# Where GpSimd asks for the tables of the later stages: ahead of the barrier, behind it, and at the end of the cross attention

## The chip, the cores and the metric

The kernel runs on one core of a Trainium2 chip. The time is the device time of one execution in microseconds (us), and the figure that counts is the median of several executions.

## The reference, cut to what matters

One token block, 1024 tokens of width 128: a gated cross attention over a masked context of 6404 rows, then a block with windowed self attention and a mixture of 32 experts, with a gate again.

```python
x = x + tanh(g_xattn) * xattn(layernorm(x), ctx, ctx, mask, Wq, bq, Wk, bk, Wv, bv, Wo, bo)
# xattn: 16 heads of 8; scores/sqrt(8), masked to -1e9, softmax over 6404, times v, times Wo
x = x + tanh(g_ffn) * ffn(layernorm(x), ...)
# ffn:
h = rmsnorm(x, attn_norm_w)
q, k, v = split(h @ qkv_w + qkv_b)            # 16 query heads, 4 key heads of 64
q, k = rope(q), rope(k)                       # sin and cos tables
y = softmax_with_sink(q @ k.T / 8, window=128, sink=attn_sink) @ v
x = x + (y @ proj_w + proj_b)
h2 = rmsnorm(x, ffn_norm_w)
top 4 of 32 experts from h2 @ gate_w + gate_b, weights by softmax
x = x + sum over experts of weight * ((silu(h2 @ Wg) * (h2 @ Wu)) @ Wdown)
```

## The kernel before

**Cross attention.** The context is cut into chunks of 126 rows; chunks that are fully masked are left out, which leaves n, and m = n - 1. The queries are cut into four blocks of 256. Pass one (`scores_one`, L264) takes scores with queries as rows to find each query's maximum; VectorE reduces them (`reduce_scores`, L281) and `close_stage` (L305 to L311) turns the maxima into three rows of negatives. These rows are stored into the query tile `q_all` by `store_maxima` (L251): half 0 by SyncE's queue, half 1 by GpSimd's. Pass two (`scores_two`, L945, then Exp on ScalarE, L1028, then `values`, L957) uses them. Stage 0 makes keys and values of the chunks, runs pass one of query block 0, and writes keys and values to scratch in HBM. Stages 1 to 3 run pass one of block s beside pass two of block s - 1; stage 4 has only pass two of block 3.

**Blocks.** Stage 0 is one program block, stages 1 to 4 are the next. All engines meet at the end of a block. In stage 0 GpSimd's part of each chunk is `body` (L472 to L483: `ones`, `prepare`, `keep_v`, `keep_k`), driven by the loop `each_chunk` (L485). Behind the loop it waits for `max_rows_ready` and stores the maxima (L486, L487).

**Loads of stages 1 to 4.** SyncE loads each chunk's keys for pass one (`k_one`, L840) and keys and values for pass two (`k_two`, L840; `v_two`, L843), with two buffers each. A load of a buffer is asked for when the chunk two before has left it (`s1_free`, `p_free`). TensorE takes a chunk's `k_two` and `v_two` with one wait on `kv_two_in0` or `kv_two_in1`. A chunk's `k_one` and `k_two` are 128 x 1008 bf16 each (0.258 MB), its `v_two` 126 x 288 f32 (0.145 MB), together 0.661 MB. SyncE's transfers are on queue q1, GpSimd's on q0.

**GpSimd in stages 1 to 4.** It first issues 35 DMAs in a row: 16 small ones (`wo`, `bv_col`, L880, L881), 14 of tables for the query and key part of the later attention (`norm_w`, `bqk`, `wvv`, `bvv`, `cs`, two halves each of `cos2` and `sin2`, four of `bq_two`, `sinks_in`, L883 to L896) and 5 for the projection and router (`wp`, `bp`, `norm2`, `wg`, `bg`, L901). Then it prepares `identb`, `band`, `bo`, `x0`, `sinks` and `neg_sinks` (L903 to L921) and, in stages 1 to 3, stores the maxima of its half as they come. By their shapes the 14 tables are 1.94 MB: 0.52 for `cs`, 1.05 for the halves of `cos2` and `sin2`, 0.13 each for `wvv` and `bvv`, 0.11 for the rest. The 5 of L901 are 0.69 MB, of which `wp` is 0.52.

**Who waits for them.** `norm_w`, `cs_in` and `two_in` are waited for in the block of the query and key projections, behind stage 4 and the output projection; `sink_in` by GpSimd itself ahead of L917; `in7` (L901's) by TensorE and VectorE ahead of L1517. The diff doesn't change a wait.

Of the kernel before, what the change touches and what calls it, by code (L numbers as in the profile page):

```python
# [36 lines left out]
P = 128  # L37
# [23 lines left out]
HF = 16  # L61
KV = 4
DH = 64
# [14 lines left out]
def head_of(g, half, jj):  # L78

    return NP * half + 2 * g + jj  # L80
# [8 lines left out]
def each_chunk(eng, m, body):  # L89

    def pairs(first):
        with eng.Fori(0, PAIRS) as pair:
            c = pair * 2 + first
            with eng.If(c < m):
                body(c, 0)
                with eng.If(c + 1 < m):
                    body(c + 1, 1)

    pairs(0)
    with eng.If(m > 2 * PAIRS):
        with eng.Fori(1, TURNS) as turn:
            with eng.If(turn * (2 * PAIRS) < m):
                pairs(turn * (2 * PAIRS))
# [14 lines left out]
def build(nc, a, out):  # L120
    with ExitStack() as root:
        def sb(name, shape, dt=F32, ctx=root):
            return ctx.enter_context(nc.sbuf_tensor(name, shape, dt))

        def sem(name):
            return root.enter_context(nc.semaphore(name))
# [17 lines left out]
        norm_w = sb("norm_w", [P, D])  # L144
        bqk = sb("bqk", [P, HF + KV])
        wvv = sb("wvv", [P, KV * DH])
        bvv = sb("bvv", [P, KV * DH])
        cs = sb("cs", [P, S])
        cos2 = sb("cos2", [P, S])
        sin2 = sb("sin2", [P, S])  # L150
        bq_two = sb("bq_two", [P, 2, HF])
        sinks_in = sb("sinks_in", [P, HF])
        sinks = sb("sinks", [P, HF])
        wp = sb("wp", [P, HF * DH // P, D])
        bp = sb("bp", [P, D])
        norm2 = sb("norm2", [P, D])
        wg = sb("wg", [P, NE])
        bg = sb("bg", [P, NE])
# [5 lines left out]
        in5, cs_in, sink_in, in7, two_in = (sem(n) for n in ("in5", "cs_in", "sink_in", "in7", "two_in"))  # L164
# [39 lines left out]
        with ExitStack() as cross:  # L204
# [42 lines left out]
            def store_maxima(eng, stage, half):  # L247

                for j in range(3):
                    r = ROWS * half + ROW_MAX + j  # L250
                    eng.dma_start(q_all[r:r + 1, :, QB * stage:QB * stage + QB],  # L251
                                  neg_p[NP * half:NP * half + NP, j, :]).then_inc(max_rows_in[half], 16)
# [62 lines left out]
            with ExitStack() as ph:  # L315
# [83 lines left out]
                def _(pool):  # L399
# [53 lines left out]
                    def keep_k(c, s):  # L453
# [3 lines left out]
                                              ).then_inc(last_copied, 1)  # L457

                    _, m = counts(pool)
                    pool.wait_ge(bias_cleared, 3)  # L460
                    for c in range(2):
# [21 lines left out]
                        keep_k(c + 1, 1 - s)  # L483

                    each_chunk(pool, m, body)  # L485
                    pool.wait_ge(max_rows_ready, 1)  # L486
                    store_maxima(pool, 0, 1)  # L487
                    pool.wait_ge(copied, 1)
# [150 lines left out]
                def _(act):  # L639
# [37 lines left out]
                    def take_v(c, s):  # L677
# [9 lines left out]
                        last.then_inc(v_ready, 1)  # L687

                    _, m = counts(act)
                    for c in range(2):  # L690
                        take_v(c, c)
# [124 lines left out]
            with ExitStack() as ph:  # L816
# [55 lines left out]
                @block.gpsimd  # L872
                def _(pool):


                    for g in range(NG):
                        for half in range(2):
                            r = 2 * DK * (2 * g + half)
                            heads = slice(DK * head_of(g, half, 0), DK * head_of(g, half, 0) + 2 * DK)
                            pool.dma_start(wo[r:r + 2 * DK, :], a["WoT"][heads, :]).then_inc(wo_in, 16)  # L880
                            pool.dma_start(bv_col[r:r + 2 * DK, :], a["bv"][heads].rearrange("(d o) -> d o", o=1)  # L881
                                           ).then_inc(wo_in, 16)
                    pool.dma_start(norm_w[:, :], a["attn_norm_w"].partition_broadcast(P)).then_inc(in5, 16)  # L883
                    for dst, src in ((bqk[:, :], a["bqk"]), (wvv[:, :], a["wvv"]),
                                     (bvv[:, :], a["bvv"].partition_broadcast(P)), (cs[:, :], a["cs"])):
                        pool.dma_start(dst, src).then_inc(cs_in, 16)

                    for half in range(2):
                        r = slice(DH * half, DH * half + DH)
                        pool.dma_start(cos2[r, :], a["cs"][0:DH, :]).then_inc(two_in, 16)  # L890
                        pool.dma_start(sin2[r, :], a["cs"][DH:P, :]).then_inc(two_in, 16)
                        for part in range(2):
                            pool.dma_start(bq_two[r, part, :],
                                           a["bqk"][DH * part:DH * part + DH, half:half + HF]
                                           ).then_inc(two_in, 16)
                    pool.dma_start(sinks_in[:, :], a["sink"].partition_broadcast(P)).then_inc(sink_in, 16)  # L896
                    for dst, src in ((wp[:, :, :], a["proj_w"]),
                                     (bp[:, :], a["proj_b"].partition_broadcast(P)),
                                     (norm2[:, :], a["ffn_norm_w"].partition_broadcast(P)),
                                     (wg[:, :], a["gate_w"]), (bg[:, :], a["gate_b"].partition_broadcast(P))):  # L900
                        pool.dma_start(dst, src).then_inc(in7, 16)  # L901

                    nc.gpsimd.tensor_copy(identb[:, :], ident)  # L903
                    for first in range(2):
                        for j in range(2):
                            nc.gpsimd.tensor_copy(band[:, first, j, :, :].rearrange("p k c -> p (k c)"),
                                                  const[:, C_BAND:C_BAND + 256]).then_inc(prepared, 1)
                    pool.wait_ge(prepared, 4)
                    for j in range(2):
                        nc.gpsimd.memset(band[:, 0, j, 0, :], NEG)  # L910
                    nc.gpsimd.tensor_scalar(bo[:, :], bo[:, :], tanhs[:, 0:1], None, ALU.mult).then_inc(prepared, 1)
                    pool.wait_ge(prepared, 5)
                    nc.gpsimd.tensor_tensor(x0[:, :, :], x0[:, :, :],
                                            bo[:, :].unsqueeze(1).broadcast_to([P, NT, D]), ALU.add)
                    pool.wait_ge(sink_in, 16)

                    nc.gpsimd.tensor_copy(sinks[:, :].rearrange("p (g h n) -> p g h n", h=2, n=2),  # L917
                                          sinks_in[:, :].rearrange("p (g n h) -> p g h n", h=2, n=2)
                                          ).then_inc(prepared, 1)
                    pool.wait_ge(prepared, 6)  # L920
                    nc.gpsimd.tensor_scalar(neg_sinks[:, :], sinks[:, :], -1.0, None, ALU.mult).then_inc(prepared, 1)  # L921
                    for stage in range(1, NB):
                        pool.wait_ge(max_rows_ready, stage + 1)
                        store_maxima(pool, stage, 1)
                    pool.wait_ge(max_rows_in[1], NB * 48)
                    pool.wait_ge(prepared, 7)

# [964 lines left out]
```

## Time and profile before

| What | us |
| --- | --- |
| median of 3 runs | 763.9 (762.66 to 764.37) |
| the profiled execution | 761.24 |
| its span | 759.4 |
| stage 0, to VectorE's last reduction | 0 to 110.7 |
| stages 1 to 4 (first load to the copy of the last sums) | 113.0 to 379.9 |
| TensorE busy | 590.0 (78% of the span) |
| VectorE busy | 469.8 (62%) |
| mean granted TensorE clock | 0.914 of full |

The profile is one execution, recorded on the chip. Its span runs from the first to the last instruction; 1.84 us of the execution's time lie outside it. A row of a timeline gives the start, the length, the engine, the line and the work, and in brackets how long the engine had been idle and what ended that. The engine names are PE (TensorE), PEld (its weight loads), DVE (VectorE), ACT (ScalarE), POOL (GpSimd) and SP (SyncE); a q behind a name is its sequencer or queue.

### The profile page before, as it was taken

Reading aid. Unit: us, or ns where it says so; the run is one execution under the profiler, and the core shown is the slowest. Engines: PE = TensorE matmul, PEld = TensorE weight load, DVE = VectorE, ACT = ScalarE, POOL = GpSimd, SP = SyncE. Lnnn points to the kernel's source line nnn. Section 1 sums busy time; section 2 is a strip of 40 time slices with the busy share of each in tenths; the row PEclk is TensorE's granted clock in tenths of the full one; section 3 lists DMA queues with packets and bytes.
Section 4 is the critical chain, followed back from the end, with each engine's and each line's share of the span. In section 5 each row is a group of like instructions: output and inputs, shape, how many; then the busy total and the mean of one; then the engine's idle time right before and its main releaser. Section 6 shows DMA issues by size and latency. Waiting matters only on the chain. (4 is left out here: it accounts for less than half of the span.)

```text
span 759.4 us, 16918 instructions
## 1 busy us (share of the span) xinstructions
PE 590.0 (78%) x5236; PEld 373.7 (49%) x5256; DVE 469.8 (62%) x765; ACT 388.9 (51%) x924; POOL 294.7 (39%) x325
## 2 busy tenths in 40 slices
PE   3588826687688688677636978999998759999995
PEld 1455513343344344222225755555557638888884
DVE  5167775587688688400076777777773446666665
ACT  1255514475577477567711125656562236666662
POOL 4557629100000000000004464444443138888882
PEclk9599967798999899899976998999999779999998
DMA  5563208340442243123230000000000045556540
GB/s 118 127 181 89 84 27 201 116 117 25 116 130 70 73 127 118 28 61 85 64 69 1 0 1 1 1 1 1 2 1 1 1 165 186 171 175 185 165 134 28
DMA packets 50139, 61.70 MB, mean 81 GB/s; under 512 B 15696, under 2 KB 43930, under 8 KB 50090
## 3 DMA queue, kind: packets, MB, share of 16 engines
q1 hardware_dynamic: 47658, 57.56, 25.9%
q0 software_dynamic: 1952, 2.74, 1.7%
q10 hardware_dynamic: 480, 0.79, 0.4%
q8 instruction: 26, 0.43, 0.2%
q14 instruction: 23, 0.19, 0.1%
HBM read 54.04 MB, written 6.93 MB: 80 GB/s over the span
## 5 line engine op out<-in xcount | busy, mean ns | idle before, releaser
L281 DVE TENSOR_REDUCE mx<-ps 128x8 f32<-128x1008 f32 x160 | 186.3, 1205 | 74.8 <-PE ps L264 74.8
L1028 ACT ACTIVATE probs<-ps 126x512 f32<-126x512 f32 x320 | 171.7, 595 | 104.5 <-PE ps L945 100.2
L957 PE MATMUL ps<-probs,v_two 126*18 126x256 f32 x1152 | 94.4, 401 | 23.4 <-ACT probs L1028 23.3
L1737 POOL TENSOR_TENSOR scaled<-silu,c_rows 128x512 f32<-128x512 f32 x64 | 82.8, 1296 | 35.4 <-DMA c_rows<-expert_weight_scratch 18.0
L945 PE MATMUL ps<-q_all,k_two 64*126 64x256 bf16 x576 | 64.3, 309 | 38.0 <-DMA v_two<-v_scratch 22.1
L1402 POOL TENSOR_TENSOR pn<-pw,recips 128x1024 f32<-128x1024 f32 x32 | 60.6, 1894 | 64.5 <-DVE recips L1431 64.5
L1377 ACT ACTIVATE pw<-ps,neg_m 128x256 f32<-128x256 f32 x128 | 59.0, 473 | 48.5 <-DVE neg_m L1417 48.5
L251 POOL DMA_DIRECT2D q_all<-neg_p x12 | 6.5, 549 | 188.2 <-DVE neg_p L311 188.2
L945 PEld LDWEIGHTS ps<-q_all,k_two 64*126 64x126 bf16 x576 | 29.2, 138 | 85.1 <-ACT probs L1028 47.3
L1700 ACT ACTIVATE silu<-ps 128x512 f32<-128x512 f32 x64 | 38.3, 599 | 51.1 <-PE ps L1464 46.8
L1756 DVE TENSOR_TENSOR ps<-scaled,ps 128x512 f32<-128x512 f32 x64 | 44.6, 696 | 31.1 <-POOL scaled L1737 31.1
L1415 DVE TENSOR_REDUCE neg<-ps 128x4 f32<-128x1024 f32 x32 | 39.2, 1225 | 26.7 <-PE ps L1332 26.7
L1770 DVE TENSOR_TENSOR a_low<-ps,a_high 128x512 fp32r<-128x512 f32 x64 | 44.3, 692 | 17.2 <-ACT a_high L1720 17.1
L1462 PE MATMUL ps<-h_high,w_high 128*128 128x512 f32 x128 | 51.5, 403 | 0.9 <-ACT silu L1700 0.9
L1463 PE MATMUL ps<-h_high,w_low 128*128 128x512 f32 x128 | 51.2, 400 | 0.0
L1464 PE MATMUL ps<-h_low,w_high 128*128 128x512 f32 x128 | 51.2, 400 | 0.0
L957 PEld LDWEIGHTS ps<-probs,v_two 126*18 126x18 f32 x1152 | 19.6, 97 | 57.3 <-ACT probs L1028 47.4
L264 PE MATMUL ps<-k_one,q_all 64*128 64x126 bf16 x864 | 44.9, 226 | 0.0
L1346 PE MATMUL ps<-const,pn 128*128 128x128 f32 x256 | 36.5, 287 | 8.7 <-POOL pn L1402 8.0
L1105 DVE RECIPROCAL recip<-ps 128x16 f32<-128x16 f32 x8 | 2.0, 255 | 66.0 <-PE ps L1079 65.7
L1438 DVE COPY pt<-ps 128x1024 f32<-128x1024 f32 x32 | 38.7, 1210 | 3.6 <-PE ps L1346 3.4
L1346 PEld LDWEIGHTS ps<-const,pn 128*128 128x128 f32 x256 | 28.8, 145 | 20.5 <-POOL pn L1402 20.3
(236 smaller groups left out, 1107.0 us busy)
## 6 DMA issues: line engine op xcount, KB each, us to landing
c_rows<-expert_weight_scratch SPq DMA_DIRECT2D x32, 512.0 KB, 3.9
k_two<-k_scratch SPq DMA_DIRECT2D x36, 252.0 KB
k_one<-k_scratch SPq DMA_DIRECT2D x27, 252.0 KB, 2.7
v_two<-v_scratch SPq DMA_DIRECT2D x36, 141.8 KB
w_raw<-in_W_up SPq DMA_DIRECT2D x32, 128.0 KB, 3.0
k_scratch<-k_out SPq DMA_DIRECT2D x10, 252.0 KB, 2.1
w_raw<-in_W_down SPq DMA_DIRECT2D x32, 64.0 KB, 3.2
v_scratch<-vv SPq DMA_DIRECT2D x11, 141.8 KB
```

What stands on the lines that cost most here:

```text
L264: last = nc.tensor.matmul(ps[:, S1 + 2 * (g % 2) + half, col:col + KC], q_all[r, 2 * g + jj, q:q + P], k_tile(r, 2 * g + jj), start=True, ...
L281: nc.vector.tensor_reduce(mx[:, s, :, 2 * g:2 * g + 2, :].rearrange("p a n t -> p a (n t)"), ps[:, b:b + 2, 0:4 * KC].rearrange("p b (n k) ...
L945: last = nc.tensor.matmul(ps[0:KC, s2_bank(stage, g, b), QB * jj:QB * jj + QB], k_tile(r, 2 * g + jj), q_all[r, 2 * g + jj, q2:q2 + QB], s ...
L957: last = nc.tensor.matmul(ps[32 * j:32 * j + VW, AC, QB * (g % 2):QB * (g % 2) + QB], v_tile(slice(v, v + VW)), probs[:, g % 2, j, :], sta ...
L1028: nc.scalar.activation(probs[:, g % 2, 2 * b:2 * b + 2, :].rearrange("k h q -> k (h q)"), ps[0:KC, s2_bank(stage, g, b), :], ACT.Exp).then ...
L1346: last = nc.tensor.transpose(ps[:, 4 + j // 2, c:c + P], pn[:, k % 2, j, P * kt:P * kt + P], ident)
L1377: last = nc.scalar.activation(pw[:, m % 2, j, :], ps[:, 2 * (m % 2) + j // 2, 256 * (j % 2):256 * (j % 2) + 256], ACT.Exp, bias=neg_m[:, t ...
L1402: nc.gpsimd.tensor_tensor(pn[:, m % 2, :, :], pw[:, m % 2, :, :], recips[:, m % 2, :].unsqueeze(2).broadcast_to([P, 4, 2 * P]), ALU.mult). ...
L1462: nc.tensor.matmul(bank, w_high[:, s, w], a_h, start=start, stop=False, skip_group_check=True)
L1463: nc.tensor.matmul(bank, w_low[:, s, w], a_h, start=False, stop=False, skip_group_check=True)
L1464: nc.tensor.matmul(bank, w_high[:, s, w], a_l, start=False, stop=True, skip_group_check=True).then_inc(signal, 1)
L1737: nc.gpsimd.tensor_tensor(scaled[:, n, :], silu[:, n, :], c_rows[:, s, 512 * n:512 * n + 512], ALU.mult).then_inc(scaled_ready, 1)
```

## The change

The 14 table DMAs go from the second block, where they stood behind the 16 small ones, to the first block: behind GpSimd's loop over the chunks and ahead of its wait for the maxima. The 5 of the projection and router go behind the maxima of stage 3, so they are issued at the start of stage 4. GpSimd's `identb` and what follows come 19 DMAs earlier.

```diff
@@ first block, GpSimd @@
                     each_chunk(pool, m, body)
+
+                    pool.dma_start(norm_w[:, :], a["attn_norm_w"].partition_broadcast(P)).then_inc(in5, 16)
+                    for dst, src in ((bqk[:, :], a["bqk"]), (wvv[:, :], a["wvv"]),
+                                     (bvv[:, :], a["bvv"].partition_broadcast(P)), (cs[:, :], a["cs"])):
+                        pool.dma_start(dst, src).then_inc(cs_in, 16)
+
+                    for half in range(2):
+                        r = slice(DH * half, DH * half + DH)
+                        pool.dma_start(cos2[r, :], a["cs"][0:DH, :]).then_inc(two_in, 16)
+                        pool.dma_start(sin2[r, :], a["cs"][DH:P, :]).then_inc(two_in, 16)
+                        for part in range(2):
+                            pool.dma_start(bq_two[r, part, :],
+                                           a["bqk"][DH * part:DH * part + DH, half:half + HF]
+                                           ).then_inc(two_in, 16)
+                    pool.dma_start(sinks_in[:, :], a["sink"].partition_broadcast(P)).then_inc(sink_in, 16)
                     pool.wait_ge(max_rows_ready, 1)
                     store_maxima(pool, 0, 1)
                     pool.wait_ge(copied, 1)
@@ second block, GpSimd @@
-                    pool.dma_start(norm_w[:, :], a["attn_norm_w"].partition_broadcast(P)).then_inc(in5, 16)
...
-                    pool.dma_start(sinks_in[:, :], a["sink"].partition_broadcast(P)).then_inc(sink_in, 16)
-                    for dst, src in ((wp[:, :, :], a["proj_w"]),
...
-                        pool.dma_start(dst, src).then_inc(in7, 16)
-
                     nc.gpsimd.tensor_copy(identb[:, :], ident)
...
                     for stage in range(1, NB):
                         pool.wait_ge(max_rows_ready, stage + 1)
                         store_maxima(pool, stage, 1)
+                    for dst, src in ((wp[:, :, :], a["proj_w"]),
+                                     (bp[:, :], a["proj_b"].partition_broadcast(P)),
+                                     (norm2[:, :], a["ffn_norm_w"].partition_broadcast(P)),
+                                     (wg[:, :], a["gate_w"]), (bg[:, :], a["gate_b"].partition_broadcast(P))):
+                        pool.dma_start(dst, src).then_inc(in7, 16)
+
```

On GpSimd, from the last branch of the loop of stage 0 to the end of the first block, there stood before (`L251` is the store of the maxima, `L315` the block's end):

```order
L103 COMPARE_AND_BRANCH
L102 UNCONDITIONAL_BRANCH
L251 DMA q_all<-neg_p 1x8x256 x3
L315 UNCONDITIONAL_BRANCH
L872 UNCONDITIONAL_BRANCH
```

and now stands:

```order
L102 UNCONDITIONAL_BRANCH
L487 DMA norm_w<-in_attn_norm_w 128x128
L490 DMA bqk<-in_bqk 128x20
L490 DMA wvv<-in_wvv 128x256
L490 DMA bvv<-in_bvv 128x256
L490 DMA cs<-in_cs 128x1024
...
L497 DMA bq_two<-in_bqk 64x16 x2
L500 DMA sinks_in<-in_sink 128x16
L251 DMA q_all<-neg_p 1x8x256 x3
L315 UNCONDITIONAL_BRANCH
```

The 14 table DMAs moved in between the loop and the store of the maxima. At the other end, on GpSimd in the second block, its last work of stages 1 to 3 stood before as:

```order
L913 TENSOR_TENSOR x<-x,bo 128x1024
L917 COPY sinks<-sinks_in 128x16
L921 TENSOR_SCALAR neg_sinks<-sinks 128x16
L251 DMA q_all<-neg_p 1x8x256 x9
L816 UNCONDITIONAL_BRANCH
```

and now as:

```order
L916 TENSOR_SCALAR neg_sinks<-sinks 128x16
L251 DMA q_all<-neg_p 1x8x256 x9
L924 DMA wp<-in_proj_w 128x1024
L924 DMA bp<-in_proj_b 128x128
L924 DMA norm<-in_ffn_norm_w 128x128
L924 DMA wg<-in_gate_w 128x32
L924 DMA bg<-in_gate_b 128x32
L831 UNCONDITIONAL_BRANCH
```

The 5 DMAs of the projection and router moved behind the nine stores of the maxima, of which the last three belong to stage 3.

## Rows read from the trace of the kernel before

**Rows 1.** The page, part 1: busy time (share of the span), instructions.

```profile
PE 590.0 (78%) x5236; PEld 373.7 (49%) x5256; DVE 469.8 (62%) x765; ACT 388.9 (51%) x924; POOL 294.7 (39%) x325
```

**Rows 2.** Waits, 94 to 142 us: total us, times, longest us.

```profile
PE ps L945 <- DMA v_two<-v_scratch: 15.8, 2, 8.3
```

**Rows 3.** Timeline, 94 to 142 us: start, length, engine, line, work, [idle before <-releaser].

```profile
110.52 0.19 DVE L288 TENSOR_TENSOR run_max<-run_max,mx 128x32 f32<-128x32 f32 x1
...
130.03 0.63 PE L957 MATMUL ps<-probs,v_two 126*18 126x256 f32 x8 [0.39 <-ACT probs L1028]
...
138.19 0.68 PE L945 MATMUL ps<-q_all,k_two 64*126 64x256 bf16 x4 [7.54 <-DMA v_two<-v_scratch]
```

**Rows 4.** Timeline of SyncE's issues, 92 to 420 us.

```profile
112.96 0.38 SPq L840 DMA_DIRECT2D k_one<-k_scratch  x1
...
126.39 0.35 SPq L843 DMA_DIRECT2D v_two<-v_scratch  x1
130.57 0.34 SPq L840 DMA_DIRECT2D k_one<-k_scratch  x1
...
146.06 0.34 SPq L840 DMA_DIRECT2D k_one<-k_scratch  x1
...
207.00 0.34 SPq L840 DMA_DIRECT2D k_one<-k_scratch  x1
...
212.83 0.34 SPq L840 DMA_DIRECT2D k_one<-k_scratch  x1
...
271.00 0.34 SPq L840 DMA_DIRECT2D k_one<-k_scratch  x1
...
276.81 0.34 SPq L840 DMA_DIRECT2D k_one<-k_scratch  x1
```

**Rows 5.** Timeline of GpSimd, 94 to 420 us.

```profile
95.98 1.03 POOL L456 COPY k_last<-k_out 128x1008 bf16<-128x1008 bf16 x1 [2.08 <-ACT k_out L675]
106.34 1.81 POOL L251 DMA_DIRECT2D q_all<-neg_p  x3 [9.34 <-DVE neg_p L311]
...
119.19 0.58 POOL L883 DMA_DIRECT2D norm_w<-in_attn_norm_w  x1
...
126.59 0.60 POOL L901 DMA_DIRECT2D wp<-in_proj_w  x1
```

**Rows 6.** DMA view, 126 to 131 us: queue, kind: packets, MB, share of 16 engines.

```profile
q0 software_dynamic: 346, 0.86, 90.5%
q1 hardware_dynamic: 70, 0.13, 12.7%
```

**Rows 7.** Stretches: us, PE, PEld, DVE, ACT, POOL busy, PEclk, DMA share, GB/s.

```profile
97.00:105.00 8.00, 2.63 (x44) 1.57 (x46) 6.21 (x11) 0.80 (x2) 0.01 (x1) 0.68 0.09 32
...
126.00:131.00 5.00, 4.12 (x68) 1.95 (x68) 4.55 (x5) 3.83 (x8) 4.97 (x12) 1.00 1.04 201
...
136.00:141.00 5.00, 2.55 (x28) 1.70 (x32) 1.50 (x2) 1.81 (x4) 0.00 (x0) 0.50 0.40 114
320.00:322.00 2.00, 1.69 (x16) 0.15 (x8) 0.00 (x0) 0.86 (x2) 0.00 (x0) 0.56 0.70 198
```

**Rows 8.** DMA view of the run: issuer, count, KB each, median us to landing.

```profile
cs<-in_cs POOLq DMA_DIRECT2D x1, 512.0 KB, 7.7
...
wp<-in_proj_w POOLq DMA_DIRECT2D x1, 512.0 KB, 9.2
```

**Rows 9.** Timeline, 312 to 332 us, the start of the last stage.

```profile
316.93 1.54 POOL L251 DMA_DIRECT2D q_all<-neg_p  x3 [65.04 <-DVE neg_p L311]
...
319.33 0.36 SPq L840 DMA_DIRECT2D k_two<-k_scratch  x1
...
319.88 0.35 SPq L843 DMA_DIRECT2D v_two<-v_scratch  x1
...
323.36 0.65 PE L945 MATMUL ps<-q_all,k_two 64*126 64x256 bf16 x8 [1.43 <-ACT oacc L1042]
```

**Rows 10.** Timeline of TensorE, 178 to 186 us.

```profile
183.71 0.59 PE L296 MATMUL ps<-const,run_max 128*16 128x128 f32 x2 [3.51 <-issue]
```

More of the change, by code:

```diff
@@ L882, in _ @@
                                            ).then_inc(wo_in, 16)
-                    pool.dma_start(norm_w[:, :], a["attn_norm_w"].partition_broadcast(P)).then_inc(in5, 16)
[L884 to L895, printed above, removed]
-                    pool.dma_start(sinks_in[:, :], a["sink"].partition_broadcast(P)).then_inc(sink_in, 16)
-                    for dst, src in ((wp[:, :, :], a["proj_w"]),
-                                     (bp[:, :], a["proj_b"].partition_broadcast(P)),
-                                     (norm2[:, :], a["ffn_norm_w"].partition_broadcast(P)),
-                                     (wg[:, :], a["gate_w"]), (bg[:, :], a["gate_b"].partition_broadcast(P))):
-                        pool.dma_start(dst, src).then_inc(in7, 16)
                     nc.gpsimd.tensor_copy(identb[:, :], ident)
```

## The prediction

> **What bounds the kernel now.** I began with the page's busy times: TensorE is busy for 590.0 us of a span of 759.4 [rows 1], so no engine is full, and what a change is worth must be read from the place it touches. The change touches transfers only. Everything it moves is asked for by GpSimd and used hundreds of microseconds later, so the tables themselves are waited for by nobody on the path, before or after. What can matter is who shares the DMA engines with them. The second view is therefore the list of waits around the place where they are issued now. It has one large entry: TensorE's second-pass scores waited twice, 15.8 us in all, for `v_two` [rows 2]. One of the two is the first chunk of stage 1, whose load can't be earlier than the barrier. The other is the third chunk: TensorE ends the second chunk's values at about 130.7 and starts again at 138.19, after 7.54 us of idle time ended by `v_two` [rows 3]. Both attention passes, the reductions and the exponentials stand still with it, and stages 1 to 4 follow each other with no slack that could swallow it, so this stall is on the path.
>
> **Why it stalls.** The third chunk's `v_two` was asked for at 126.39 [rows 4] and used at 138.19 [rows 3], 11.8 us later. GpSimd had issued the 14 tables from 119.19 to 126.59 and the five others behind them, to about 129.2 [rows 5]. From 126 to 131 us the 16 engines were full (share 1.04, 201 GB/s) [rows 7]; GpSimd's queue q0 had 90.5% of them and SyncE's q1 12.7%, 0.13 MB [rows 6]. So the chunk's 0.661 MB stood behind 2.6 MB of tables (1.94 + 0.69). The single `cs` took 7.7 us to land and `wp` 9.2 [rows 8].
>
> **What the stall costs.** A stage is its own template. SyncE asks for the fourth chunk when TensorE has left the second, and for the fifth when it has left the third, so the distance between these two issues is the third chunk's time. In stage 1 it is 146.06 - 130.57 = 15.49 us, in stage 2 212.83 - 207.00 = 5.83, in stage 3 276.81 - 271.00 = 5.81 [rows 4]. The third chunk of stage 1 thus costs **9.7 us** more than its twins. 7.5 of it are the idle time [rows 3]; the other 2.2 are the granted clock, 1.00 in 126 to 131 us and 0.50 (1.2 GHz) in 136 to 141, after TensorE had stood idle [rows 7]. The twins run the same instructions with the same loads, and no table beside them.
>
> **Part one, the 14 tables behind the loop.** GpSimd's last work in the loop ends at 97.01, and it then sits for 9.34 us until the maxima are ready at 106.34 [rows 5]. The 14 issues took 126.59 - 119.19 = 7.40 us; set at 97.0 they end at 104.4, which leaves 1.9 us before the store of the maxima. If they slip beyond that, the store (1.81 us, ending now at 108.15) still has until 110.71, when VectorE ends the block [rows 3, 5]: 2.6 us more, 4.5 in all. The transfers: from 97 to 105 us the engines are nearly idle (share 0.09, 32 GB/s) [rows 7]. At the 201 GB/s that they made of these tables [rows 7], 1.94 MB takes 9.7 us, so an estimate of their end is 97.0 + 1.3 to start + 9.7 = 108; by another bound the last issue at 104.4 plus the 7.7 of `cs` under full load is 112.1. The first load of stage 1 is asked for at 112.96 [rows 4]. Both are ahead of it. SyncE's and GpSimd's stores of the maxima come into the tail and may land later; they are needed only when the first chunk is there, over 4 us behind. GpSimd's wait at the end of its loop, an instruction fetch, isn't in the trace; the nearest row is TensorE's 3.51 us with nothing to wait for behind the loop of stage 1 [rows 10], so between 0 and 3.5 us, which the 4.5 cover. I take **0** for this part, with 0 to 2 us as bounds (the tail of the tables beside the first loads).
>
> **GpSimd's own work in stage 1** (`identb` to `neg_sinks`) starts 19 issues earlier. Nobody waits for it in stages 1 to 3, before or after, and it runs on no queue: nothing. With the tables gone, only the 16 small DMAs remain on q0 in stage 1.
>
> **What is late next in stage 1.** With the third chunk's loads alone on the engines, TensorE waits for nothing there, as in stages 2 and 3. So the whole of the 9.7 us comes off.
>
> **Part two, the five DMAs in stage 4.** They follow the store of the maxima, which starts at 316.93 and takes 1.54 us [rows 9], so they are issued from 318.5 to 321. SyncE asks for the first chunk's `k_two` at 319.33 and its `v_two` at 319.88, and TensorE uses them at 323.36, where its wait was ended by ScalarE's copy and not by them [rows 9]. Here a cover is thin. From 320 to 322 us the engines moved 198 GB/s [rows 7], 0.40 MB, which is just that chunk (0.258 + 0.145), so its data was there at about 322.0 and had 0 to 1.4 us to spare, by how long its signal took. Now 0.69 MB are asked for just ahead of it or among it. If all of it goes first, as q0 did in [rows 6], the chunk comes 0.69 / 0.20 = 3.4 us later, and TensorE starts 2.0 to 3.4 us late. If only `wp` goes first, 2.6 us, and 1.2 to 2.6 late. I take **2.0 us**, near to [rows 6] but with the later four small DMAs behind the chunk, and 0.7 to 3.4 as bounds. The second chunk's load is used about 6 us later and is covered.
>
> One rule speaks to this. In [rows 6] q0, which had begun first, kept seven times q1's share. The Trainium skill (DMA: Bandwidth & Descriptors, Queues, rings and completion order) says that each DMA engine takes turns between the queues that have work, a packet at a time. By it the chunk would have half of the engines at once, its 0.40 MB would take 4.1 us and not 2.0, and less the 1.4 to spare the loss is 0.7 us, for a time 1.3 us below my forecast. The trace doesn't agree with that rule for 126 to 131 us.
>
> **The sum.** -9.7 + 0 + 2.0 = **-7.7 us**. The profiled execution took 761.24 us, 759.4 of span and 1.84 around it, so it would take 753.5. The median of the runs is 2.7 above that execution; the same step from it gives 763.9 - 7.7 = **756.2 us**.
>
> **The rivals.**
> 1. Stage 4 pays little or nothing, because the chunk's packets take turns with `wp` or its signal had all of 1.4 us to spare. For it: the five are small beside the 1.94 MB, and are issued only 0.8 us ahead of `k_two`. Against it: [rows 6]. -9.7 + 0 to 0.7: 754.2 to 754.9, 754.5.
> 2. The gain is half lost at the barrier. GpSimd's list starts or runs late, so the tables still move when the first loads are asked for, 2 us, and stage 4 pays its 3.4: -9.7 + 2 + 3.4 = -4.3, 759.6. For it: GpSimd issues beside VectorE's reductions, and its wait behind the loop is unknown. Against it: 4.5 us of room, and at 119 to 127 us it issued beside the same reductions at 0.53 us each.
> 3. Slower: GpSimd's list is what the barrier waits for. The place is the end of the first block, where the store of its half of the maxima is queued behind the 14 issues. At 2.5 times the price, 1.32 us an issue, the list ends at 115.5, the store at 117.3, and the first load, 2.25 us behind the end of the block's work (112.96 - 110.71), is asked for at 119.6, 6.6 us late; the tables' tail gives 3 more and stage 4 3.4: -9.7 + 13.0 = +3.3, 767.2. It decides the sign from about twice the price. The Trainium skill (SBUF — State Buffer) has a rule for it: VectorE in a mode with two ports locks GpSimd out of writing descriptors. Against it: the work beside it is nearly all the reduction that also ran beside the list before.
> 4. The change doesn't remove the stall: the third chunk's wait is something else, as an instruction fetch of the first turn of the loop. Then 763.9 + 2.0 = 765.9. Against it: the twins in stages 2 and 3, and q1's 12.7% [rows 4, 6].
> 5. The fetch of 3.51 us in stage 1 [rows 10] falls elsewhere with the new timing and goes: 752.7.
>
> **How the numbers follow.** Chances: forecast 0.55, rival 1 0.22, rival 2 0.10, rival 3 0.05, rival 4 0.05, rival 5 0.03. The likeliest is the forecast, 756.2. A range of 752.5 to 760.5 takes in the forecast with its bounds, the rivals 1, 2 and 5, and leaves 3 and 4 out, a tenth, and with the fringe of the spread between runs (1.7 us in the three) some 0.15. What the measurement can tell from no change is about 0.2%, 1.5 us. Faster by more than that: 0.55 + 0.22 + 0.03 + 0.09 of rival 2 = 0.89. Within it: 0.01 of rival 2 and 0.02 of rival 4 = 0.03. Slower: rival 3 and the rest of 4 = 0.08.
>
> **What would show each step.** Right: GpSimd's 14 issues between 97 and 105 us, DMA traffic there and almost none from 109 to 113; the first load of stage 1 still at about 113.0; the waits of stage 1 with only one entry for `v_two`; the distance from the fourth chunk's issue to the fifth's down from 15.5 to 5.8 us; the clock at 1.00 through the third chunk; in stage 4 TensorE's first second-pass scores ended by `v_two` and some 2 us late against the store of the maxima (6.4 us behind it before [rows 9]). Wrong: a store of the maxima by GpSimd well behind SyncE's, a first load more than 1 us later against VectorE's last reduction, a third chunk that still takes over 8 us, or a stage 4 that starts over 4 us late.

## The result and the profile after

| | before | changed | change |
| --- | --- | --- | --- |
| median of 8 runs each | 761.98 us | 756.85 us | -5.1 us |
| ratio | | 0.9941 | 95% interval 0.9918 to 0.9963, so -2.8 to -6.2 us |
| the profiled execution | 761.24 us | 756.29 us | -4.95 us |
| its span | 759.4 us | 754.5 us | -4.9 us |

The prediction was 756.2 us, 7.7 below the kernel before. The changed kernel is faster, and its time lies in the range, but the gain is 4.5 us by the ratio, some three fifths of what was forecast. That the time itself is only 0.7 us off is in part luck: the forecast started from 763.9 us, the median of three runs, and the median of all eight is 761.98; from there the same step gives 754.3. The page's busy times answer to [rows 1]: the work is the same.

```profile
PE 588.3 (78%) x5236; PEld 373.4 (49%) x5256; DVE 469.0 (62%) x765; ACT 388.7 (52%) x924; POOL 294.2 (39%) x325
```

**The stall of the third chunk is gone, and with it all of its 9.7 us.** SyncE's issues in the changed kernel, to be set beside [rows 4] (`L855` and `L858` are the loads):

```profile
106.60 2.24 SPq L251 DMA_DIRECT2D q_all<-neg_p  x3
115.20 0.38 SPq L855 DMA_DIRECT2D k_one<-k_scratch  x1
...
129.05 0.35 SPq L858 DMA_DIRECT2D v_two<-v_scratch  x1
133.42 0.34 SPq L855 DMA_DIRECT2D k_one<-k_scratch  x1
...
139.25 0.34 SPq L855 DMA_DIRECT2D k_one<-k_scratch  x1
...
198.83 0.34 SPq L855 DMA_DIRECT2D k_one<-k_scratch  x1
...
204.65 0.34 SPq L855 DMA_DIRECT2D k_one<-k_scratch  x1
...
308.13 2.06 SPq L251 DMA_DIRECT2D q_all<-neg_p  x3
```

From the fourth chunk's load at 133.42 to the fifth's at 139.25 it is 5.83 us, where it was 15.49; the twin in stage 2 (198.83 to 204.65) takes 5.82. The queue view of 126 to 131 us [rows 6] now has q1 alone, 0.59 MB where it had 0.13, and the clock stays at 1.00 where it had been at 0.50 behind the stall [rows 7]:

```profile
q1 hardware_dynamic: 351, 0.59, 39.3%
```

```profile
97.00:105.00 8.00, 2.75 (x35) 1.25 (x34) 6.33 (x9) 1.34 (x2) 7.97 (x15) 0.59 0.75 175
126.00:131.00 5.00, 4.15 (x80) 2.14 (x74) 3.86 (x6) 3.66 (x7) 0.90 (x3) 1.00 0.39 117
136.00:141.00 5.00, 4.15 (x80) 2.28 (x79) 4.24 (x5) 3.78 (x8) 0.00 (x0) 1.00 0.25 66
```

The first row shows where the 14 tables went: from 97 to 105 us the engines are at 0.75 of their time where they were at 0.09. GpSimd issued them from 97.58 to 105.2, and its store of the maxima still followed at once on VectorE's last operation on them (106.86, 0.29 us behind it):

```profile
97.58 0.76 POOL L487 DMA_DIRECT2D norm_w<-in_attn_norm_w  x1
...
104.57 0.61 POOL L500 DMA_DIRECT2D sinks_in<-in_sink  x1
106.86 1.56 POOL L251 DMA_DIRECT2D q_all<-neg_p  x3 [1.68 <-DVE neg_p L311]
```

**The first loss: the barrier behind stage 0.** VectorE's last work of the block, and the first things of the next one, in the changed kernel (all engines, 94 to 142 us):

```profile
111.07 0.19 DVE L288 TENSOR_TENSOR run_max<-run_max,mx 128x32 f32<-128x32 f32 x1
113.72 0.53 POOL L895 DMA_DIRECT2D wo<-in_WoT  x1 [5.29 <-POOLq L315]
...
114.62 0.27 DVE L1051 MEMSET zeros<- 128x256 uint32 x1 [3.36 <-issue]
...
115.20 0.38 SPq L855 DMA_DIRECT2D k_one<-k_scratch  x1
...
120.29 0.69 PE L946 MATMUL ps<-q_all,k_two 64*126 64x256 bf16 x4 [10.83 <-DMA v_two<-v_scratch]
```

VectorE ends at 111.26 and SyncE's first load of stage 1 follows at 115.20, 3.94 us later. Before it was 110.71 and 112.96 [rows 3, 4], 2.25 us. So 1.69 us are lost, though no packet moves from 111 to 113 us and hardly a byte up to 116 (3 GB/s). The instructions at the block's end (L315) tell who held it. First the kernel before, then the changed one (least, median and greatest time in ns of the one instruction, then its start in us):

```profile
L315 POOLq DRAIN  x1: 2014/2014/2014, 107.4 to 107.4; - x1
...
L315 DVEq DRAIN  x1: 232/232/232, 110.5 to 110.5; - x1
L315 SPq EVENT_SEMAPHORE  x1: 17/17/17, 110.9 to 110.9; - x1
```

```profile
L315 POOLq DRAIN  x1: 5097/5097/5097, 107.9 to 107.9; - x1
...
L315 DVEq DRAIN  x1: 230/230/230, 111.1 to 111.1; - x1
L315 SPq EVENT_SEMAPHORE  x1: 17/17/17, 113.2 to 113.2; - x1
```

GpSimd's DRAIN at the block's end took 2.01 us and ended at 109.4, ahead of VectorE's. In the changed kernel it takes 5.10 us and ends at 113.0; VectorE has been ready since 111.3, and SyncE passes at 113.2. Ahead of this DRAIN stand the three stores of the maxima, on the queue of the tables. Their time from issue to landing, before and after:

```profile
DMA to landing us min/median/max: 1.6/1.6/2.0
```

```profile
DMA to landing us min/median/max: 3.6/4.2/4.3
```

Landing here is the arrival of a transfer's completion signal. The last packet of q0 in this block moved at 110.5; the signal of GpSimd's last store, issued at 107.92, came at 112.24, and the DRAIN ended 0.75 us behind it. Before, the last signal came at 109.21 and the DRAIN ended at 109.39.

**The second loss: the start of stage 4.** The five DMAs of the projection and router (`L924`) and TensorE's first second-pass scores there, to be set beside [rows 9]:

```profile
309.88 0.58 POOL L924 DMA_DIRECT2D wp<-in_proj_w  x1
...
310.79 0.36 SPq L855 DMA_DIRECT2D k_two<-k_scratch  x1
...
311.35 0.35 SPq L858 DMA_DIRECT2D v_two<-v_scratch  x1
...
312.05 0.53 POOL L924 DMA_DIRECT2D bg<-in_gate_b  x1
...
317.53 0.72 PEld L946 LDWEIGHTS ps<-q_all,k_two 64*126 64x126 bf16 x8 [3.22 <-issue]
```

TensorE stood idle for 4.11 us, until `v_two` was there; before it was 1.43 us, ended by ScalarE's copy. From SyncE's store of the maxima to these scores it was 323.36 - 316.67 = 6.69 us and is 317.53 - 308.13 = 9.40. From there to the load of the third chunk (330.12 before, 324.73 after) it was 6.76 us and is 7.20, with a granted clock of 0.57 over the chunk where it was 0.75. Together 3.15 us. Only the first part, 2.7 us, can be laid to the five: in the seven kernels below that don't wait for `v_two` here, the second distance is anything from 6.9 to 7.4 us. The queues of 312 to 314 us look like [rows 6]:

```profile
q0 software_dynamic: 114, 0.37, 89.4%
q1 hardware_dynamic: 46, 0.09, 15.2%
```

The sum of the three, -9.66 + 1.69 + 3.15 = -4.82 us, comes to the difference of the spans, -4.9. That it does so to 0.1 us is luck: the stretches between moved by up to 1.2 us each, in both directions (the first store of the maxima is 0.55 later, stage 2 is 1.2 shorter), and these happen to cancel.

### The profile page after: what moved, and what is told of

The parts are those of the page before. It is cut to its first block and busy times, and to the rows that moved or that the text cites. A ratio compares the mean times of both kernels' runs of the same rounds, so it can differ in the third digit from the quotient of the medians.

```text
span 754.5 us, 16918 instructions
## 1 busy us (share of the span) xinstructions
PE 588.3 (78%) x5236; PEld 373.4 (49%) x5256; DVE 469.0 (62%) x765; ACT 388.7 (52%) x924; POOL 294.2 (39%) x325
## 5 line engine op out<-in xcount | busy, mean ns | idle before, releaser
L251 POOL DMA_DIRECT2D q_all<-neg_p x12 | 6.2, 519 | 180.0 <-DVE neg_p L311 180.0
```

## The experiments

All ran beside the kernel before, on the same chip. The third column is VectorE's last work of the first block to SyncE's first load of stage 1, the fourth the distance of [rows 4] for the third chunk, the fifth TensorE's wait for `v_two` at the start of stage 4.

| Kernel | GpSimd's DRAIN, us | to first load | third chunk | stage 4 | ratio to before (95%) |
| --- | --- | --- | --- | --- | --- |
| before | 2.01 | 2.25 | 15.5 | none | 1 |
| changed | 5.10 | 3.94 | 5.8 | 4.1 | 0.9941 (0.9918 to 0.9963) |
| c_changed_again | 5.56 | 4.40 | 5.8 | 4.2 | 0.9942 (0.9918 to 0.9966) |
| e1_tables_only | 5.16 | 4.00 | 5.9 | none | 0.9904 (0.9870 to 0.9937) |
| e2_five_only | 1.99 | 2.25 | 11.5 | 3.6 | 1.0017 (0.9996 to 1.0037) |
| e3_scalar_queue | 5.79 | 4.66 | 5.8 | none | 0.9919 (0.9893 to 0.9945) |
| e4_14_small | 2.27 | 2.25 | 12.9 | none | one run only, 760.62 us |
| e5_part_behind_loop | 1.97 | 2.25 | 5.8 | none | 0.9879 (0.9849 to 0.9908) |
| e6_all_in_stage_2 | 2.04 | 2.25 | 5.8 | none | 0.9896 (0.9865 to 0.9928) |
| e7_one_more_cs | 8.53 | 7.46 | 5.8 | 3.5 | 0.9986 (0.9968 to 1.0004) |
| e8_five_later | 5.40 | 4.23 | 6.3 | none | 0.9898 (0.9863 to 0.9934) |
| e9_stores_by_sync | 0.46 | 3.59 | 5.3 | none | 0.9923 (0.9900 to 0.9945) |

**One part at a time.** e1_tables_only leaves the five where they stood:

```diff
--- changed
+++ e1_tables_only (second block, GpSimd)
+                    for dst, src in ((wp[:, :, :], a["proj_w"]),
...
+                        pool.dma_start(dst, src).then_inc(in7, 16)
+
                     nc.gpsimd.tensor_copy(identb[:, :], ident)
...
                         store_maxima(pool, stage, 1)
-                    for dst, src in ((wp[:, :, :], a["proj_w"]),
...
-                        pool.dma_start(dst, src).then_inc(in7, 16)
```

> The 14 tables behind GpSimd's loop as in the changed kernel; the five of the projection and router (0.69 MB) where they stood before, ahead of identb. Theory: the changed kernel gained 9.7 us in the third chunk of stage 1, lost 1.7 at the first barrier (GpSimd's DRAIN 5.10 us against 2.01) and 3.2 at the start of stage 4. Here the five are issued at about 121.5 to 124, when the loads of the first two chunks have landed and those of the third are not asked for before 127.9, so nobody waits for them: stage 4 starts as before, with no wait for v_two, and the time is 9.7 - 1.7 = 8.0 us below the kernel before. Rival (the five weigh nothing in stage 4, their start there was late for another cause): about 5 us below, as the changed kernel. Rival 2 (any table in stage 1 delays the third chunk): a wait of 2 us or more for v_two at the third chunk, 6 us below or less.

Measured: 756.07 us against 762.11, by the ratio 7.3 us below the kernel before (4.8 to 9.9). The third chunk is free (5.93 us, with 0.3 us of wait for `v_two`), the barrier costs what it cost in the changed kernel, and stage 4 starts without a wait. So the five do no harm in stage 1 once the 14 are out of the way, and the wait in stage 4 was theirs.

e2_five_only does the opposite; the 14 stay in the second block:

```diff
--- changed
+++ e2_five_only
@@ first block, GpSimd @@
                     each_chunk(pool, m, body)
-
-                    pool.dma_start(norm_w[:, :], a["attn_norm_w"].partition_broadcast(P)).then_inc(in5, 16)
...
-                    pool.dma_start(sinks_in[:, :], a["sink"].partition_broadcast(P)).then_inc(sink_in, 16)
                     pool.wait_ge(max_rows_ready, 1)
@@ second block, GpSimd @@
+                    pool.dma_start(norm_w[:, :], a["attn_norm_w"].partition_broadcast(P)).then_inc(in5, 16)
...
+                    pool.dma_start(sinks_in[:, :], a["sink"].partition_broadcast(P)).then_inc(sink_in, 16)
                     nc.gpsimd.tensor_copy(identb[:, :], ident)
```

> Only the five of the projection and router go to stage 4; the 14 tables stand in the second block as before. Theory: the third chunk of stage 1 now stands behind 1.94 MB and not 2.63, so its stall shrinks from 7.5 us by 0.69 / 0.20 = 3.4 to about 4, the first barrier costs what it did (DRAIN near 2.0 us), and stage 4 starts 3.2 us late: within 1 us of the kernel before. Rival (the queue of the tables doesn't set the stall): the stall stays at 7.5 us and the time is 3 us above the kernel before.

Measured: 762.78 us against 762.11, no change that can be told. With 1.94 MB ahead and not 2.63, the wait for `v_two` at the third chunk is 4.7 us where it was 7.5, and stage 4 waits 3.6: the two cancel, as the theory had it. The 7.5 is one profile, though. e4_14_small (below) has the same second block as the kernel before, and there the same wait was 5.9 us and the distance 12.9 and not 15.5. Over the whole of stage 1, from its first load to its store of the maxima, the two took 73.7 and 72.4 us, e2_five_only 69.2, and the nine kernels without the 14 tables in stage 1 63.8 to 65.2, 64.3 in the mean. Against this mean the tables and the five cost stage 1 8 to 9.4 us, and the tables alone 4.9. The queues between 126 and 131 us in e2_five_only:

```profile
q0 software_dynamic: 344, 0.90, 85.8%
q1 hardware_dynamic: 96, 0.19, 16.5%
```

**What holds the barrier.** e3_scalar_queue takes the tables away from GpSimd and keeps their bytes at the same place:

```diff
--- e1_tables_only
+++ e3_scalar_queue (first block)
@@ ScalarE @@
                     act.wait_ge(tanh_ready, 1)
+                    act.dma_start(norm_w[:, :], a["attn_norm_w"].partition_broadcast(P)).then_inc(in5, 16)
...
+                    act.dma_start(sinks_in[:, :], a["sink"].partition_broadcast(P)).then_inc(sink_in, 16)
@@ GpSimd @@
                     each_chunk(pool, m, body)
-                    pool.dma_start(norm_w[:, :], a["attn_norm_w"].partition_broadcast(P)).then_inc(in5, 16)
...
-                    pool.dma_start(sinks_in[:, :], a["sink"].partition_broadcast(P)).then_inc(sink_in, 16)
```

> As e1_tables_only, but the 14 tables are asked for by ScalarE's queue in the first block, behind the tanh at 98.4, while ScalarE has nothing to do; GpSimd issues only its three stores there. Theory (what holds the barrier is GpSimd's DRAIN, which waits for what GpSimd itself has in flight): DRAIN back at about 2 us, first load of stage 1 2.25 us behind VectorE's last work and not 3.9, 1.7 us faster than e1_tables_only, 9.7 us below the kernel before. Rival (the barrier is held because the engines are busy with any tables, as by an instruction fetch behind them): DRAIN or the barrier as long as in e1_tables_only, 8.0 us below.

The theory failed here, in its first form. GpSimd issues three stores of 4 KB and nothing else, and its DRAIN is the longest of all but one:

```profile
L315 POOLq DRAIN  x1: 5789/5789/5789, 106.3 to 106.3; - x1
```

```profile
DMA to landing us min/median/max: 4.8/4.9/5.4
```

The stores took 4.9 us to land, where they took 1.6 before: ScalarE's queue had the engines (1.02 of their time from 105 to 107 us), and the stores' being on another queue didn't help them. The time is 6.2 us below the kernel before, no better than e1_tables_only.

e4_14_small is the other half of the question, 14 issues with no bytes to speak of:

```diff
--- before
+++ e4_14_small (first block, GpSimd)
                     each_chunk(pool, m, body)
+                    for i in range(14):
+                        pool.dma_start(spare[:, i, :], a["gate_w"][:, 0:8]).then_inc(spare_in, 16)
                     pool.wait_ge(max_rows_ready, 1)
```

> The kernel before with 14 more DMAs of 4 KB each (8 columns of the router's weights into a spare tile) behind GpSimd's loop, where the changed kernel issues the tables. Theory (the DRAIN lasts until the bytes have moved): the small ones are done by 107, the DRAIN is near the 2.0 us of the kernel before and the first load of stage 1 comes 2.25 us behind VectorE's last work. Rival (the DRAIN's length goes by the number of DMAs that GpSimd has issued): it is near the 5.1 us of the changed kernel though hardly a byte moves.

```profile
L315 POOLq DRAIN  x1: 2269/2269/2269, 107.9 to 107.9; - x1
```

2.27 us, and the first load 2.25 behind VectorE. The number of issues isn't it. From here on the theory read: the DRAIN lasts until the last of GpSimd's own stores has landed, and these land late while others' bytes fill the engines. e7_one_more_cs gives it a dose:

```diff
--- changed
+++ e7_one_more_cs (first block, GpSimd)
                     each_chunk(pool, m, body)
+                    pool.dma_start(spare[:, :], a["cs"]).then_inc(spare_in, 16)
```

> The changed kernel with cs asked for once more, into a spare tile, ahead of the 14 tables behind GpSimd's loop: 0.52 MB more, 15 issues. Theory (GpSimd's DRAIN lasts until its stores of the maxima have landed, and they stand behind the table bytes): bytes cost 1 us per 0.20 MB, so the DRAIN is 2.6 us longer than the changed kernel's 5.1 to 5.6, near 7.9, the first load of stage 1 comes 2.6 us later, and the time is 2.6 us above the changed kernel, some 2 us below the kernel before. Rival (the DRAIN has one long value once tables are in flight, whatever their size): DRAIN at 5 to 5.6 us and the changed kernel's time.

```profile
L315 POOLq DRAIN  x1: 8532/8532/8532, 107.3 to 107.3; - x1
```

```profile
DMA to landing us min/median/max: 4.9/5.7/7.8
```

0.52 MB more make the DRAIN 3.0 to 3.4 us longer than in the two profiles of the changed kernel (5.10 and 5.56), and the first load comes 3.1 to 3.5 later. The time is 1.1 us below the kernel before (2.4 below to 0.3 above), 3.3 above the changed kernel by the ratios. The forecast was 2.6; the dose works, at 1 us per 0.16 MB.

e9_stores_by_sync takes away the stores too:

```diff
--- e3_scalar_queue
+++ e9_stores_by_sync (first block)
@@ GpSimd @@
-                    pool.wait_ge(max_rows_ready, 1)
-                    store_maxima(pool, 0, 1)
@@ SyncE @@
                     store_maxima(sp, 0, 0)
+                    store_maxima(sp, 0, 1)
```

(The moved stores have a semaphore of their own, and the waits for them were changed to it; this isn't shown.)

> As e3_scalar_queue (the 14 tables by ScalarE's queue, the five where they stood before), but SyncE's queue makes both halves' stores of the maxima of stage 0, on a semaphore of its own, so GpSimd issues no DMA behind its loop. Theory (the DRAIN waits for GpSimd's own transfers alone, and only an engine with such a DRAIN holds the barrier): the same bytes move at the same time, yet GpSimd's DRAIN at the block's end is under 0.5 us, the first load of stage 1 comes 2.3 us behind the block's last work (SyncE's six stores, near 110, or VectorE's), against 4.7 in e3_scalar_queue: 2 us below e3_scalar_queue, some 9 below the kernel before. The stores land later than TensorE needs them by no more than the first chunk's loads. Rival (the barrier is held by the bytes in flight, whoever asked for them, or by an instruction fetch): the first load still comes over 4 us behind.

```profile
L325 POOLq DRAIN  x1: 464/464/464, 97.6 to 97.6; - x1
...
L325 DVEq DRAIN  x1: 230/230/230, 111.5 to 111.5; - x1
...
L325 SPq DRAIN  x1: 13/13/13, 113.0 to 113.0; - x1
L325 SPq EVENT_SEMAPHORE  x1: 17/17/17, 113.2 to 113.2; - x1
```

GpSimd's DRAIN is 0.46 us and out of the way. But the first load still comes 3.6 us behind VectorE: SyncE's six stores take 4.68 us to issue, it is ready at 113.0, and now it is the last. The forecast of some 9 us missed this; measured are 5.9 below (4.2 to 7.6). That GpSimd's DRAIN is short with nothing of its own in flight fits the theory and isn't proof of it, since here it ran at 97.6, before ScalarE asked for the first table at 98.80. The better proof is in the other eleven profiles, of which four have no table behind the loop, one has 0.85 MB and six have 1.94 or more: in each the DRAIN ends 0.2 to 0.8 us behind the landing of GpSimd's last store, whether that comes 1.6 or 7.8 us behind its issue.

**What the best place is worth.** e5_part_behind_loop keeps behind the loop what the engines can move before the stores, 0.85 MB, and puts the rest between the loads of stage 2:

```diff
--- changed
+++ e5_part_behind_loop (GpSimd)
@@ first block @@
-                    for half in range(2):
-                        r = slice(DH * half, DH * half + DH)
...
-                    pool.dma_start(sinks_in[:, :], a["sink"].partition_broadcast(P)).then_inc(sink_in, 16)
@@ second block @@
+                    pool.dma_start(sinks_in[:, :], a["sink"].partition_broadcast(P)).then_inc(sink_in, 16)
                     nc.gpsimd.tensor_copy(identb[:, :], ident)
...
                     for stage in range(1, NB):
+                        if stage == 2:
+                            for c, load in enumerate((lambda: load_half(0), lambda: load_half(1), load_wp, load_rest)):
+                                pool.wait_ge(stage_sems[2]["s1_free"], 4 * (c + 2) + 2 + S1_START)
+                                load()
                         pool.wait_ge(max_rows_ready, stage + 1)
                         store_maxima(pool, stage, 1)
```

(`load_half(half)` issues the half's `cos2`, `sin2` and two `bq_two`; `load_rest` the four behind `wp`.)

> Only norm_w, bqk, wvv, bvv and cs (0.85 MB of the 1.94) stay behind GpSimd's loop. The halves of cos2, sin2 and bq_two, wp, and the last four are asked for in stage 2, one group a chunk, each when the chunk's loads have landed (a wait on s1_free half a chunk behind them). Theory, as the runs so far have shaped it: GpSimd's DRAIN lasts until the last of its three stores of the maxima has landed, and they land late only while table bytes still move. 0.85 MB / 0.20 is 4.3 us, done by 103, ahead of the stores: DRAIN back at 2 to 2.3 us, first load of stage 1 2.25 us behind VectorE, no wait at the third chunk, no late start of stage 4: 9.7 us below the kernel before, 1.7 + 3.2 = 4.9 below the changed kernel. Rival (any table behind the loop lengthens the DRAIN): DRAIN over 4 us, 8.0 below. Rival 2 (the groups in stage 2 make waits for v_two there): less by these waits.

e6_all_in_stage_2 has six such groups in stage 2 (`norm_w` to `bvv`; `cs`; the two halves; `wp`; the last four) and no table behind the loop:

> No table behind the loop: all of them in stage 2, six groups of at most 0.54 MB, one a chunk, each half a chunk behind the chunk's loads (sinks_in alone stays in front). Theory: no transfer meets a wait that matters; DRAIN at 2.0 us, no stall at the third chunk of stage 1, stage 4 clean: 9.7 us below the kernel before, as e5_part_behind_loop. Rival (bytes cost the same wherever they go, since the chunks' loads have little room): each group delays its next chunk by 1 us or more, gain 4 us or less.

Both came out as the theory had it. In e5_part_behind_loop GpSimd's DRAIN and the landing of its stores are those of the kernel before, and stage 4 is clean:

```profile
L315 POOLq DRAIN  x1: 1973/1973/1973, 107.3 to 107.3; - x1
```

```profile
DMA to landing us min/median/max: 1.6/1.6/1.6
```

```profile
313.89 0.65 PE L952 MATMUL ps<-q_all,k_two 64*126 64x256 bf16 x8 [1.41 <-ACT oacc L1049]
```

Medians 752.81 and 753.52 us against 761.83 for the kernel before and 757.37 for the changed kernel, run beside them. By the ratios e5_part_behind_loop is 9.2 us below the kernel before (7.0 to 11.5), e6_all_in_stage_2 7.9 (5.5 to 10.3); the difference between the two is inside their intervals. The groups of 0.17 to 0.54 MB between the chunks' loads made one wait of 0.2 us in stage 2. e5_part_behind_loop beats both kernels: its interval doesn't touch those of the changed kernel. Its waits count on at least six chunks, which the input here has; for other masks they would have to be bound to the number of chunks.

e8_five_later leaves the 14 as in the changed kernel and holds the five back inside stage 4:

```diff
--- changed
+++ e8_five_later (second block, GpSimd, behind the maxima of stage 3)
+                    pool.wait_ge(stage_sems[NB]["p_free"], 6 + P_START)
+                    pool.dma_start(wp[:, :, :], a["proj_w"]).then_inc(in7, 16)
+                    pool.wait_ge(stage_sems[NB]["p_free"], 10 + P_START)
-                    for dst, src in ((wp[:, :, :], a["proj_w"]),
-                                     (bp[:, :], a["proj_b"].partition_broadcast(P)),
+                    for dst, src in ((bp[:, :], a["proj_b"].partition_broadcast(P)),
```

> The changed kernel with the five of the projection and router held back in stage 4: wp half a chunk behind the loads of the third chunk, the other four a chunk later (waits on p_free). Theory: stage 4 starts as before, with at most 1 to 2 us of wait for v_two, the barrier stays as in the changed kernel: 3.2 us below the changed kernel, 8.0 below the kernel before. Rival (TensorE's late start of stage 4 isn't from the five): as the changed kernel.

7.8 us below the kernel before (5.0 to 10.4), and TensorE's start of stage 4 ended by ScalarE's copy, 1.43 us idle, as before. Its interval and the changed kernel's overlap, so the times alone don't show the 3.2 us that were expected between them; the profile shows the wait gone.

c_changed_again was the changed kernel beside these three:

> The changed kernel once more, as the yardstick of the next three, which run beside it. From the first comparison: 4.5 to 5.1 us below the kernel before; in the profile a DRAIN of GpSimd near 5 us at the end of the first block, and TensorE 3 to 4 us late for v_two at the start of stage 4.

4.4 us below, DRAIN 5.56 us, 4.2 us of wait for `v_two` at stage 4: the first result stands.

## Why the prediction was right and wrong, point by point

- **The stall and its price: right.** The twin's measure gave 9.7 us; the distance fell from 15.49 to 5.83, 9.66. The 2.2 us of it that weren't idle time but clock came back too. The size rests on one profile of the kernel before; by e4_14_small, with the same tables there, it would be 7.1, and by the length of stage 1 it is 8 to 9.4. The gain of e5_part_behind_loop, which has neither loss, is 9.2 (7.0 to 11.5). That bytes set the wait is shown by e2_five_only, where fewer of them leave less of it.
- **GpSimd's issues: right.** 14 issues from 97.58 to 105.2, 7.6 us against 7.4 forecast, and the store of the maxima not delayed. There was next to no fetch behind the loop.
- **"I take 0 for this part": wrong, this is the step that failed.** The prediction counted the issue of the store (1.81 us, 4.5 us of room) and the landing only against TensorE's need for the rows, which it put over 4 us behind. It left out that GpSimd closes the block with a DRAIN that lasts until the stores have landed. So the barrier waits for the landing of GpSimd's last store, and that stood behind 1.94 MB: 4.2 us for 1.6. The cost is 1.7 us (2.2 in the second profile), at the upper bound of the 0 to 2 that were given for another mechanism, the tables' tail beside the first loads; that it nearly fits them is luck. There was no such tail: the last q0 packet had gone by 110.5, and the loads began at 115.2. The estimate of the end of the traffic (108 by rate) was some 2.5 us early. One of the signs that the prediction named for being wrong, a first load more than 1 us later against VectorE's last reduction, did appear.
- **Stage 4: right in its mechanism, mis-sized.** 2.0 us with bounds of 0.7 to 3.4; it measured 2.7 of later start. The other 0.4 of the 3.15 lie in the first chunk, at a lower clock, and kernels without the wait scatter there by as much. The end at which all of the five go first (2.0 to 3.4) was the nearer.
- **The rule weighed there: it gave the wrong number, but [rows 6] doesn't refute it.** By it the chunk would have had half of the engines at once, and the loss been 0.7 us; it was 2.7. But the shares of [rows 6], as those of 312 to 314 us here and of e2_five_only, are means over a stretch in which SyncE's queue at first had nothing at all. SyncE asked for the third chunk's `k_one` at 125.21, and its first packet moved at 129.44, 4.2 us later; in the changed kernel, with the engines free, that takes 0.96 us (127.86 to 128.82), at the start of stage 4 behind the five 2.4 (310.79 to 313.20). Once its packets flowed, the later queue did get about half. The kernel before, 130 to 131 us:

```profile
q0 software_dynamic: 61, 0.12, 55.9%
q1 hardware_dynamic: 54, 0.10, 48.6%
```

  The Trainium skill (DMA: Bandwidth & Descriptors, Queues, rings and completion order) speaks of turns of a packet each. The trace shows none until the later queue's first packet moves, and shares near to even turns after that. The profile's packets have 4 KB at most here, and nothing tells whether they are what the page calls a packet; why the first ones come so late is open.
- **The rivals.** Rival 2 (-4.3 us, 759.6) had the sum nearly right, with the wrong mechanism for its 2 us. Rival 3 named the right place, GpSimd as the one for whom the barrier waits, but by a slow list of issues; each took 0.54 us, as before. Rivals 1, 4 and 5 fell: TensorE's fetch of 3.5 us at the close of stage 1 is still there (3.35 us with nothing to wait for; a 16 KB transfer of the instruction queue falls in it, at 174.3).
- **The numbers.** -9.7 + 0 + 2.0 = -7.7 was forecast, -9.66 + 1.69 + 3.15 = -4.8 came.

## What to carry to other kernels

A transfer that nobody waits for still costs what its bytes delay, and a small store or a first load just behind it is what they delay. When work is moved ahead of a barrier, ask for each engine what it must see landed there, not only when it has issued its last instruction; and where a steady loop leaves the DMA engines idle between its loads, feed the tables in there, in pieces of half a megabyte, each just after a chunk's loads have landed. A stage that runs several times is its own template: the distance between the same two issues in a disturbed and an undisturbed turn gives the price of a stall, clock and all, better than the idle time does; but take it from more than one profile where there are any, since here it was 15.5 in one and 12.9 in another.

## What the runs showed of the hardware

- GpSimd's DRAIN at the end of a block, with three stores of 4 KB ahead of it, ended 0.2 to 0.8 us behind the last of their landings in all eleven profiles: 2.0 to 2.3 us long when they landed in 1.6 to 2.0, 5.1 to 5.8 us in 3.6 to 5.4, 8.5 us in up to 7.8. SyncE's DRAIN took 13 ns, under 2 us behind its own stores of the maxima.
- Here it made no difference by which queue the bytes came: 1.94 MB by ScalarE's queue delayed GpSimd's stores as much (median 4.9 us to landing) as the same bytes by GpSimd's own (4.1 to 4.7).
- A load on SyncE's queue moved its first packet 1.0 us after its issue when the engines were free, 2.4 us after it behind the 0.69 MB of the five, and 3.4 to 4.2 us after it at the third chunk behind the tables (e4_14_small, e2_five_only, before).
- From the last engine's readiness to SyncE's first load it is 2.2 to 2.3 us in each profile in which the last one can be named: VectorE before and in e5_part_behind_loop (110.7 to 112.9), GpSimd in the changed kernel (113.0 to 115.2), in e3_scalar_queue (112.1 to 114.3) and e7_one_more_cs (115.9 to 118.1), SyncE in e9_stores_by_sync (113.0 to 115.3).
